# A Mamba mixer kernel: four products of y per half on ScalarE instead of three, and the work between the scans placed at other units

## The chip, the cores and the metric

The kernel runs on one core of a Trainium2 chip. The metric is the device time of one execution, in microseconds (us); the number that stands for a kernel is the median over its runs.

## What is computed

One layer on an image batch of 2 x 512 channels x 4096 tokens, in float32. First a Mamba mixer with a residual, then a mixture of feed-forward experts with a residual. The change is in the mixer alone. Cut to what matters:

```
xz = xn @ in_proj_w.T ; xin, z = split(xz)         # xn: normalized x, 1024 inner channels
xs = silu(causal_conv4(xin) + conv_b)
dt, B, C = split(xs @ x_proj_w.T)                  # 32, 16 and 16 columns
delta = softplus(dt @ dt_proj_w.T + dt_proj_b)
for each token t, channel d and state n (16 states):
    h[d,n] = exp(delta[t,d] * A[d,n]) * h[d,n] + delta[t,d] * xs[t,d] * B[t,n]
    y[t,d] = sum over n of h[d,n] * C[t,n]
out = ((y + xs * D_skip) * silu(z)) @ out_proj_w.T ; x = x + out
```

So y is a sum of 16 products h x C, one for each state.

## The kernel before

**Tiling.** The 8192 tokens go through the mixer in 32 chunks of T = 256 tokens (16 for each image). The 1024 inner channels are 8 tiles of 128 partitions, in two halves of 4 tiles. A *unit* is one state of one half, so a chunk has UNITS = 32 units: units 0 to 15 are half 0 and units 16 to 31 are half 1. Unit u of half h works on state n = u mod 16.

**One unit, on five engines.** ScalarE (ACT) writes the decay `da` into PSUM with four exponentials (`decay`, L959 to L969); there are two slots, so the decay of unit u waits for the scan of unit u - 2. GpSimd (POOL) writes du x B into one of four `dbh` slots (`inject`, L350 to L365), and with it copies out the last column of an earlier unit (`keep_state`). VectorE (DVE) scans in place (`scan`, L1233 to L1239). TensorE (PE) turns h around by eight transposes, four for each of two token groups, into the one buffer `h_tok` (`turn_h`, L542 to L550); it waits until the product of the unit before has been read (`wait_y`). Then VectorE multiplies `h_tok` by C and adds to `y_t`, two instructions (`add_y`, L1241 to L1250). As LAG is 1, VectorE does the product of unit u behind the scan of unit u + 1.

**The states in BEGIN.** For the states n in BEGIN = (0, 11, 14) VectorE does no product. ScalarE writes h_tok x C there by two instructions (`first_y`, L971 to L985): for n = 0 into `y_t`, which begins the sum of that half, for n = 11 and n = 14 into tiles of their own, `y_x`, which the two halves share. `turn_back` (PE, L552 to L569) adds `y_t` and the `y_x` tiles in PSUM, by one transpose for each of the parts, two channel tiles and two token groups, on top of xs x D_skip. A half has two `turn_back`, a chunk four. The `y_x` of half 1 may be written once `turn_back` 1 of half 0 (TB1) has read them.

**What lies between the units.** While chunk k is scanned, the engines prepare chunk k + 1 (input projection `in_tile`, convolution `take_xin`, `make_tap`, `add_tap`, `silu_u`, `x_proj`, `dt_pair` and `soft`, which makes delta, `turn_c` and `take_c`), normalize chunk k + 2 (`token_mean`, `square1`, `rstd1`, `centre1`, `scale1`, `affine`) and finish chunk k - 1 (`gate`, `out_tile`, `take_x2`, `centre2`, `square2`, `rstd2`, `scale2`). `first_decay` and `make_carry` on POOL and `first_exps` on ScalarE carry the state over a chunk's edge; `make_du` makes delta x xs of a half. Each engine's order is written out by hand as a list of "after unit u do this": POOL from L420, PE from L701, ScalarE from L1099, VectorE from L1298. Every engine runs its list strictly in order.

**The ring.** All matmul results but `h_tok` go through `ring`, two PSUM banks used in turn. RING (L69 to L71) gives the order of its users: a user may begin once the one two places before it has been read. `soft` of half 0 reads DT0 and DT1, `soft` of half 1 reads DT2 and DT3, `centre2` reads MEAN2, and `scale1` reads VAR1.

After the mixer the experts follow (L1341 on). They are the same in both kernels.

## Time and profile before

| | |
|---|---|
| median of 3 runs | 5119.6 us (5119.27 to 5131.42) |
| the profiled execution | 5127.43 us, its span in the profile 5125.6 us |
| mixer | from the start to about 3700 us, 32 chunks |
| experts | from about 3700 us to the end |
| busy over the span | PE 93%, DVE 76%, ACT 70%, POOL 66% |
| granted TensorE clock, mean | 0.972 |

Busy time of an engine is the time in which it executes; a share of the whole span averages the mixer, in which VectorE is busy throughout, and the experts, in which it is mostly idle. So the table of shares does not name the bound of the mixer; a view cut to the mixer does. An instruction's duration in the profile includes its start and its end, which overlap those of its neighbours, so the distance from one start to the next is a little shorter than the duration.

### The profile page before, as it was taken

To read this page: it belongs to the slowest core of one execution; us is meant where nothing else is said; L and a number is where in the kernel's file an instruction comes from. 1 tells how busy PE (TensorE), PEld (TensorE's weight loads), DVE (VectorE), ACT (ScalarE), POOL (GpSimd) and SP (SyncE) were. 2 spreads that over 40 slices of the span, in tenths; PEclk is the share of its full clock that TensorE was granted. 3 is DMA by queue.
4 is the path that set the end of the run, shared out by engine and by line. 5 is a ranking of instruction groups with operands and counts; after the bars stand their busy time and mean duration, and the time that the engine had idled before them with its cause. 6 is when DMAs were issued, how large, how long until landed. Compare 5 with 4: busy or idle time off the path is not lost. (4 is left out here: it accounts for less than half of the span.)

```text
span 5125.6 us, 73809 instructions
## 1 busy us (share of the span) xinstructions
PE 4743.5 (93%) x25011; PEld 3928.1 (77%) x25011; DVE 3896.7 (76%) x3682; ACT 3578.0 (70%) x7283; POOL 3394.4 (66%) x3845
## 2 busy tenths in 40 slices
PE   7899999999999999999999999998699999999999
PEld 5777777777777777777777777777588888888887
DVE  4999999999999999999999999999732222222221
ACT  7888888988888898888889888988422222222222
POOL 6999999999999999999999999999410000000000
PEclk8999999999999999999999999999799999999999
DMA  2111111111112111111211111111220101010110
GB/s 95 50 55 56 62 60 55 56 57 56 54 59 65 54 54 59 55 56 58 62 55 56 54 59 55 56 63 50 85 74 25 50 25 50 25 50 25 40 35 17
DMA packets 139310, 272.50 MB, mean 53 GB/s; under 512 B 12561, under 2 KB 46225, under 8 KB 138546
## 3 DMA queue, kind: packets, MB, share of 16 engines
q1 hardware_dynamic: 138936, 267.77, 16.3%
q8 instruction: 203, 3.33, 0.3%
q14 instruction: 171, 1.40, 0.1%
HBM read 216.86 MB, written 50.86 MB: 52 GB/s over the span
## 5 line engine op out<-in xcount | busy, mean ns | idle before, releaser
L361 POOL TENSOR_TENSOR dbh<-du,b_rep 128x1020 f32<-128x1020 f32 x1024 | 2415.2, 2359 | 63.0 <-PE h_tok L548 54.2
L1238 DVE TENSOR_TENSOR_SCAN dbh<-da,dbh 128x1024 f32<-128x1024 f32 x1024 | 2319.3, 2277 | 15.2 <-POOL dbh L364 7.8
L967 ACT ACTIVATE da<-delta,neg_a 128x255 f32<-128x255 f32 x4096 | 1702.8, 468 | 264.3 <-DVE dbh L1238 261.1
L548 PE MATMUL h_tok<-ident,dbh 128*128 128x128 f32 x8192 | 1170.7, 283 | 298.3 <-DVE y_t L1249 275.1
L548 PEld LDWEIGHTS h_tok<-ident,dbh 128*128 128x128 f32 x8192 | 941.9, 144 | 570.6 <-DVE dbh L1238 401.0
L1249 DVE SCALAR_TENSOR_TENSOR y_t<-h_tok,c_tok,y_t 128x512 f32<-128x512 f32 x1664 | 1151.7, 733 | 31.2 <-PE h_tok L548 31.1
L511 PE MATMUL ring<-xn,w_big 128*128 128x256 f32 x4096 | 1031.6, 396 | 8.1 <-ACT xn L869 4.4
L1598 DVE SCALAR_TENSOR_TENSOR g_lo<-g,wf,g_hi 128x512 fp32r<-128x512 f32 x256 | 194.3, 759 | 1068.4 <-ACT g_hi L1559 1068.4
L1555 ACT ACTIVATE g<-h_ps,early 128x512 f32<-128x512 f32 x256 | 176.3, 688 | 1014.4 <-PE h_ps L1503 1014.4
L511 PEld LDWEIGHTS ring<-xn,w_big 128*128 128x128 f32 x4096 | 785.0, 200 | 125.1 <-ACT delta L951 16.0
L325 POOL TENSOR_TENSOR cv<-cv,taps 128x512 f32<-128x512 f32 x384 | 491.3, 1280 | 51.1 <-ACT taps L897 38.9
L580 PE MATMUL ring<-zs,w_out 128*128 128x256 f32 x2048 | 494.6, 380 | 0.0
L580 PEld LDWEIGHTS ring<-zs,w_out 128*128 128x128 f32 x2048 | 375.2, 190 | 43.5
L1516 PE MATMUL acc<-g_hi,w_hi 128*128 128x512 f32 x1024 | 398.5, 389 | 0.5 <-DVE g_lo L1598 0.5
L1516 PE MATMUL acc<-g_lo,w_hi 128*128 128x512 f32 x1024 | 398.4, 389 | 0.0
L1516 PE MATMUL acc<-g_hi,w_lo 128*128 128x512 f32 x1024 | 398.4, 389 | 0.0
L897 ACT ACTIVATE taps<-xin,vec 128x256 f32<-128x256 f32 x768 | 340.8, 506 | 0.1
L1503 PE MATMUL h_ps<-t_hi,w_hi 128*128 128x512 f32 x1024 | 274.8, 390 | 0.9 <-DVE t_lo L1593 0.9
L1503 PE MATMUL h_ps<-t_hi,w_lo 128*128 128x512 f32 x1024 | 274.5, 390 | 0.0
L1503 PE MATMUL h_ps<-t_lo,w_hi 128*128 128x512 f32 x1024 | 273.7, 389 | 0.0
L1503 PEld LDWEIGHTS h_ps<-t_hi,w_hi 128*128 128x128 f32 x1024 | 192.6, 188 | 41.2 <-issue 1.3
L1516 PEld LDWEIGHTS acc<-g_hi,w_hi 128*128 128x128 f32 x1024 | 192.1, 188 | 40.9 <-DVE g_lo L1598 0.9
(124 smaller groups left out, 5177.4 us busy)
## 6 DMA issues: line engine op xcount, KB each, us to landing
b_rep<-b_scr SPq DMA_DIRECT2D x512, 256.0 KB, 3.2
x_t<-in_x SPq DMA_DIRECT2D x32, 512.0 KB, 4.6
x<-in_x SPq DMA_DIRECT2D x32, 512.0 KB, 4.6
x_scr<-x SPq DMA_DIRECT2D x32, 512.0 KB, 4.2
tn_scr<-d SPq DMA_DIRECT2D x32, 512.0 KB, 4.3
tn<-tn_scr SPq DMA_DIRECT2D x32, 512.0 KB, 6.7
x2t<-x_scr SPq DMA_DIRECT2D x32, 512.0 KB, 5.4
out<-x2t SPq DMA_DIRECT2D x16, 1024.0 KB, 5.1
```

What stands on the lines that cost most here:

```text
L325: pool.tensor_tensor(cv[:, d, :], cv[:, d, :], taps[:, j], ALU.add).then_inc(conv_step, 1)
L361: pool.tensor_tensor(slot[:, :, 1:T], du[:, half, :, 1:T], rep, ALU.mult)
L511: mm = pe.matmul(dst[:, tile * T:tile * T + T], w_in[:, kt, m * P:m * P + P], xn[:, kt, :], start=kt == 0, stop=kt == KT - 1)
L548: mm = pe.transpose(h_tok[:, ts, d * P:d * P + P], dbh[:, unit % HS, d, ts * P:ts * P + P], ident[:, :])
L580: mm = pe.matmul(dst[:, (m % 2) * T:(m % 2) * T + T], w_out[:, d, m * P:m * P + P], zs[:, c % 2, d, :], start=False, stop=d == DT - 1)
L897: last = act.activation(taps[:, j, tile, :], xin[:, d, j:j + T], ACT.Copy, scale=vec[:, V_CW + d * TAPS + j:V_CW + d * TAPS + j + 1])
L967: last = act.activation(da[:, unit % DS, d, 1:T], delta[:, k % 2, HT * half + d, 1:T], ACT.Exp, scale=neg_a[:, HT * half + d, n:n + 1])
L1238: dve.tensor_tensor_scan(h, da[:, unit % DS].rearrange("p a t -> p (a t)"), h, 0.0, ALU.mult, ALU.add).then_inc(h_ready, 1)
L1249: dve.scalar_tensor_tensor(acc, h_tok[:, ts, :], c_tok[:, k % 2, ts, n:n + 1], acc, ALU.mult, ALU.add).then_inc(y_added, 1)
L1503: mm = pe.matmul(h_ps[:, f % 4, :], w[:, kt, cols], t[:, parity, kt, :], start=i == 0, stop=i == len(terms) - 1)
L1516: mm = pe.matmul(acc[:, m, :], w[:, f, cols], t[:, f % 2, :], start=f == 0 and i == 0, stop=f == FT - 1 and i == 2)
L1598: dve.scalar_tensor_tensor(g_lo[:, f % 2, :], g[:, f % 2, :], wf[:, f, image:image + 1], g_hi[:, f % 2, :], ALU.mult, ALU.subtract).then_i ...
```

## The change

BEGIN becomes (0, 10, 12, 14). VectorE drops one more product per half, ScalarE does one more, and `y_x` has three tiles instead of two, shared by the halves as before. `turn_back` takes four parts instead of three. TURN_C stands ahead of TB0 in the ring. The work between the units is placed at other units on POOL, PE and ScalarE, and `gate` 0 on VectorE one unit later; the first chunk has the same moves. Nothing moves on the queue of SyncE. The diff, cut to the constants and to the parts of the steady loops that the text speaks of:

```diff
--- before.py
+++ after.py
@@ -37,7 +37,7 @@
 HS = 4
 DS = 2
 LAG = 1
-BEGIN = (0, 11, 14)
+BEGIN = (0, 10, 12, 14)
 BP = 4
 TF = 512
 FCPB = TOKENS // TF
@@ -67,12 +67,12 @@
 TB_GROUP = (TB0, TB1, TB2, TB3)
 
 RING = ((TB2, -1), (XIN0, 1), (TB3, -1), (XIN1, 1), (OUT01, -1), (XIN2, 1), (XIN3, 1), (OUT23, -1), (Z01, 1),
-        (MEAN1, 2), (Z23, 1), (X_PROJ, 1), (MEAN2, -1), (DT0, 1), (DT1, 1), (TB0, 0), (TURN_C, 1), (TB1, 0),
+        (MEAN1, 2), (Z23, 1), (X_PROJ, 1), (MEAN2, -1), (DT0, 1), (DT1, 1), (TURN_C, 1), (TB0, 0), (TB1, 0),
         (Z45, 1), (VAR1, 2), (DT2, 1), (DT3, 1), (Z67, 1), (VAR2, -1))
 RING_FIRST = ((0, MEAN1), (0, VAR1), (0, XIN0), (0, XIN1), (0, XIN2), (0, XIN3), (0, Z01), (1, MEAN1), (0, Z23),
               (0, X_PROJ), (0, DT0), (0, DT1), (0, TURN_C), (0, Z45), (1, VAR1), (0, DT2), (0, DT3), (0, Z67),
               (1, XIN0), (1, XIN1), (1, XIN2), (1, XIN3), (1, Z01), (2, MEAN1), (1, Z23), (1, X_PROJ), (1, DT0),
-              (1, DT1), (0, TB0), (1, TURN_C), (0, TB1), (1, Z45), (2, VAR1), (1, DT2), (1, DT3), (1, Z67))
+              (1, DT1), (1, TURN_C), (0, TB0), (0, TB1), (1, Z45), (2, VAR1), (1, DT2), (1, DT3), (1, Z67))
...
@@ -422,57 +420,55 @@
                 for unit in range(UNITS):
                     if scans:
                         inject(k, unit)
-                    if unit == 1:
+                    if unit == 2:
                         if scans and not first_of_image(k):
                             first_decay(k, 1)
-                    elif unit == 2:
+                    elif unit == 4:
+                        if late:
+                            sum_tokens(k - 2)
+                    elif unit == 5:
+                        if prepare:
+                            keep_tail(k + 1)
+                    elif unit == 6:
                         if scans:
                             make_du(k, 1)
-                    elif unit == 4:
+                    elif unit == 7:
+                        if prepare:
+                            add_tap(k + 1, 0, 0)
+                    elif unit == 9:
+                        if prepare:
+                            add_tap(k + 1, 0, 1)
+                    elif unit == 10:
+                        if prepare:
+                            add_tap(k + 1, 0, 2)
+                    elif unit == 11:
                         if scans:
                             make_carry(k, 1)
-                    elif unit == 8:
-                        if prepare:
-                            add_tap(k + 1, 0, 0)
-                            add_tap(k + 1, 0, 1)
-                    elif unit == 10:
-                        if prepare:
-                            add_tap(k + 1, 0, 2)
-                    elif unit == 12:
-                        if late:
-                            sum_tokens(k - 2)
                     elif unit == 13:
                         if prepare:
                             add_tap(k + 1, 1, 0)
                     elif unit == 14:
                         if prepare:
                             add_tap(k + 1, 1, 1)
+                            add_tap(k + 1, 1, 2)
                     elif unit == 15:
                         if prepare:
-                            add_tap(k + 1, 1, 2)
-                    elif unit == 16:
-                        if prepare:
                             add_tap(k + 1, 2, 0)
-                    elif unit == 17:
+                    elif unit == 18:
                         if prepare:
                             add_tap(k + 1, 2, 1)
-                    elif unit == 18:
+                    elif unit == 19:
                         if prepare:
                             add_tap(k + 1, 2, 2)
-                    elif unit == 19:
+                    elif unit == 20:
                         if prepare:
                             add_tap(k + 1, 3, 0)
-                    elif unit == 20:
-                        if prepare:
                             add_tap(k + 1, 3, 1)
                             add_tap(k + 1, 3, 2)
-                    elif unit == 24:
-                        if normalize:
-                            keep_tail(k + 2)
-                    elif unit == 25:
+                    elif unit == 27:
                         if prepare and not first_of_image(k + 1):
                             first_decay(k + 1, 0)
-                    elif unit == 29:
+                    elif unit == 30:
                         if prepare:
                             make_du(k + 1, 0)
                             make_carry(k + 1, 0)
...
+                    elif unit == 12:
+                        if finish:
+                            out_tile(k - 1, 2, 0)
+                            out_tile(k - 1, 2, 1)
+                            out_tile(k - 1, 2, 2)
                         if prepare:
                             in_tile(k + 1, 6, 1)
-                        if finish:
-                            out_tile(k - 1, 2, 0)
-                    elif unit == 12:
-                        if finish:
-                            out_tile(k - 1, 2, 1)
+                    elif unit == 13:
                         if prepare:
                             in_tile(k + 1, 7, 0)
-                    elif unit == 13:
-                        if finish:
-                            out_tile(k - 1, 2, 2)
+                    elif unit == 14:
+                        if finish:
...
                     elif unit == 22:
                         if finish:
                             token_mean(k - 1, MEAN2, x2)
-                    elif unit == 23:
                         if prepare:
                             dt_pair(k + 1, 0)
                             dt_pair(k + 1, 1)
+                    elif unit == 23:
+                        if prepare:
+                            turn_c(k + 1)
+                    elif unit == 24:
                         if scans:
                             turn_back(k, 0)
-                        if prepare:
-                            turn_c(k + 1)
                     elif unit == 25:
                         if scans:
                             turn_back(k, 1)
...
                     elif unit == 12:
                         if prepare:
                             make_tap(k + 1, 1, 2)
+                        if scans:
+                            first_y(k, 0, 1)
+                        if finish:
+                            take_x2(k - 1, 0)
                     elif unit == 13:
                         if prepare:
                             take_xin(k + 1, 2)
                         if scans:
-                            first_y(k, 0, 1)
+                            first_y(k, 0, 2)
+                    elif unit == 14:
                         if prepare:
                             make_tap(k + 1, 2, 0)
-                    elif unit == 14:
+                    elif unit == 15:
                         if prepare:
                             make_tap(k + 1, 2, 1)
                     elif unit == 16:
-                        if prepare:
-                            make_tap(k + 1, 2, 2)
                         if scans:
-                            first_y(k, 0, 2)
+                            first_y(k, 0, 3)
                     elif unit == 17:
...
                             silu_u(k + 1)
-                    elif unit == 23:
-                        if prepare:
-                            take_z(k + 1, 1)
+                    elif unit == 22:
                         if normalize:
                             square1(k + 2)
+                    elif unit == 23:
+                        if prepare:
+                            take_z(k + 1, 1)
                     elif unit == 24:
                         if prepare:
                             take_xd(k + 1)
                     elif unit == 25:
                         if prepare:
                             soft(k + 1, 0)
-                            take_c(k + 1)
                     elif unit == 26:
-                        if finish:
-                            square2(k - 1)
-                    elif unit == 27:
                         if prepare and not first_of_image(k + 1):
                             first_exps(k + 1, 0)
-                    elif unit == 29:
+                    elif unit == 27:
+                        if prepare:
+                            take_c(k + 1)
+                    elif unit == 28:
                         if scans:
                             first_y(k, 1, 1)
+                        if finish:
+                            square2(k - 1)
+                    elif unit == 30:
                         if prepare:
                             take_z(k + 1, 2)
-                    elif unit == 30:
                         if normalize:
                             rstd1(k + 2)
+                        if scans:
+                            first_y(k, 1, 2)
                     elif unit == 31:
                         if prepare:
                             soft(k + 1, 1)
@@ -1319,7 +1328,7 @@
                     elif unit == 23:
                         if finish:
                             centre2(k - 1)
-                    elif unit == 25:
+                    elif unit == 26:
                         if scans:
                             gate(k, 0)
```

The rest of the diff moves, in the same way, the `in_tile` and `out_tile` pieces of units 2 to 16, `x_proj` and `dt_pair` 2 on PE, and `silu_z` (unit 8 to 7), `first_exps` of half 1 (4 to 7) and `take_xin` 1 (10 to 8) on ScalarE.

## Rows read from the trace of the kernel before

**Rows 1.** Busy time by stretch: from, to, length, then busy us of each engine (instructions), granted clock.

```profile
200.00:3500.00 3300.00, 3029.95 (x17271) 2514.82 (x17270) 3268.89 (x2904) 2937.50 (x6199) 3096.74 (x3516) 0.98 0.18 57
...
3735.00:5100.00 1365.00, 1364.13 (x6019) 1129.25 (x6018) 305.10 (x458) 354.91 (x502) 0.00 (x0) 1.00 0.12 38
```

**Rows 2.** VectorE's waits from 200 to 3500 us: total us, times, longest us.

```profile
DVE y_t L1249 <- PE h_tok L548: 24.2, 19, 1.6
DVE dbh L1238 <- POOL dbh L364: 6.1, 29, 0.5
```

**Rows 3.** Groups by line, 2000 to 2560 us: busy, mean ns of one, idle before.

```profile
L361 POOL TENSOR_TENSOR dbh<-du,b_rep 128x1020 f32<-128x1020 f32 x160 | 377.4, 2359 | 6.6 <-PE h_tok L548 5.4
L1238 DVE TENSOR_TENSOR_SCAN dbh<-da,dbh 128x1024 f32<-128x1024 f32 x160 | 362.5, 2277 | 1.2 <-POOL dbh L364 1.0
...
L1249 DVE SCALAR_TENSOR_TENSOR y_t<-h_tok,c_tok,y_t 128x512 f32<-128x512 f32 x258 | 178.6, 733 | 5.2 <-PE h_tok L548 5.2
...
L984 ACT ACTIVATE y_x<-h_tok,c_tok 128x512 f32<-128x512 f32 x40 | 25.2, 679 | 3.2 <-PE h_tok L548 3.1
```

**Rows 4.** VectorE's timeline, one instruction of two chunks: start us, length us.

```profile
475.07 1.21 DVE L1224 TENSOR_TENSOR x_t<-x_t,ring 128x1024 f32<-128x1024 f32 x1
...
1037.37 1.21 DVE L1224 TENSOR_TENSOR x_t<-x_t,ring 128x1024 f32<-128x1024 f32 x1
```

**Rows 5.** VectorE's timeline: scan 21 of a chunk; a product and a double scan.

```profile
1939.92 2.29 DVE L1238 TENSOR_TENSOR_SCAN dbh<-da,dbh 128x1024 f32<-128x1024 f32 x1 [0.21 <-POOL dbh L364]
...
2037.73 1.39 DVE L1249 SCALAR_TENSOR_TENSOR y_t<-h_tok,c_tok,y_t 128x512 f32<-128x512 f32 x2
2039.04 4.46 DVE L1238 TENSOR_TENSOR_SCAN dbh<-da,dbh 128x1024 f32<-128x1024 f32 x2
```

**Rows 6.** PE's timeline, parts of turn_back 2: y_t, two y_x, y_t again.

```profile
2100.04 0.27 PE L565 MATMUL ring<-ident,y_t 128*128 128x128 f32 x1
...
2100.37 0.27 PE L565 MATMUL ring<-ident,y_t 128*128 128x128 f32 x1
```

**Rows 7.** ScalarE's timeline, units 13 and 14: decay, take_xin, first_y, decay.

```profile
2136.20 1.67 ACT L967 ACTIVATE da<-delta,neg_a 128x255 f32<-128x255 f32 x4 [0.53 <-DVE dbh L1238]
2137.82 1.00 ACT L885 ACTIVATE cv<-ring,vec 128x256 f32<-128x256 f32 x2
...
2139.19 1.26 ACT L984 ACTIVATE y_x<-h_tok,c_tok 128x512 f32<-128x512 f32 x2
2140.33 0.91 ACT L897 ACTIVATE taps<-xin,vec 128x256 f32<-128x256 f32 x2
```

**Rows 8.** ScalarE's timeline, units 30, 31 and 0 of the next chunk.

```profile
2195.47 1.67 ACT L967 ACTIVATE da<-delta,neg_a 128x255 f32<-128x255 f32 x4 [0.62 <-DVE dbh L1238]
...
2197.82 1.66 ACT L967 ACTIVATE da<-delta,neg_a 128x255 f32<-128x255 f32 x4
2199.49 1.28 ACT L945 ACT_TABLE_LOAD   x1
...
2203.18 1.67 ACT L967 ACTIVATE da<-delta,neg_a 128x255 f32<-128x255 f32 x4
```

**Rows 9.** POOL's timeline behind unit 20: inject, two add_tap, the next inject.

```profile
2158.33 2.41 POOL L361 TENSOR_TENSOR dbh<-du,b_rep 128x1020 f32<-128x1020 f32 x1
...
2160.91 2.73 POOL L325 TENSOR_TENSOR cv<-cv,taps 128x512 f32<-128x512 f32 x2
2163.60 2.37 POOL L361 TENSOR_TENSOR dbh<-du,b_rep 128x1020 f32<-128x1020 f32 x1
```

**Rows 10.** Stretches of 4 us at a chunk's edge, columns as in rows 1.

```profile
2084.00:2088.00 4.00, 3.00 (x15) 2.00 (x14) 4.00 (x5) 3.94 (x8) 3.98 (x5) 0.86 0.02 6
2088.00:2092.00 4.00, 4.00 (x10) 2.77 (x9) 4.00 (x4) 3.14 (x6) 3.99 (x7) 0.50 0.16 59
```

**Rows 11.** PE's timeline in units 23 and 24: turn_h, dt_pair 0 and 1.

```profile
2176.41 1.22 PE L548 MATMUL h_tok<-ident,dbh 128*128 128x128 f32 x8 [0.55 <-DVE y_t L1249]
2177.56 1.99 PE L538 MATMUL ring<-xd,w_dt 33*128 33x256 f32 x8
```

197 lines of the change are left out of this document (100 added, 97 removed).

## The prediction

> **What bounds the kernel now.** I read four views. First the busy time by stretch [rows 1]: from 200 to 3500 us VectorE is busy 3268.89 of 3300 us, 99%, while PE has 3029.95, POOL 3096.74 and ScalarE 2937.50. From 3735 us on PE alone is full; that part stays as it is. So the mixer is VectorE's. Then VectorE's waits in the same stretch [rows 2]: 24.2 us for `h_tok`, always before a product, and 6.1 us for POOL's `dbh`; together 30.3 us, which is nearly all that VectorE is idle (31.1). One instruction five chunks apart [rows 4] gives the period: (1037.37 - 475.07) / 5 = 112.46 us a chunk, so the stretch holds 29.3 chunks and a chunk has 30.3 / 29.3 = 1.03 us of VectorE waits. The other engines are idle in a chunk for: PE (3300 - 3029.95) / 29.3 = 9.2 us, POOL 6.9 us, ScalarE 12.4 us. Last the groups and the timeline of VectorE [rows 3, 5]: a scan has 2.28 us, a pair of products takes 1.31 us from start to start (2039.04 - 2037.73), and where ScalarE does the product two scans follow each other, 4.46 us together. What is to be seen: each product taken from VectorE shortens the bound by 1.3 us, and three other engines are close behind.
>
> **VectorE.** Each half loses one pair of products: 2 x 1.30 = 2.60 us a chunk, 32 x 2.60 = 83 us in all. Moving `gate` 0 by one unit costs VectorE nothing; the work is the same. If no new wait arose, this would be the whole effect.
>
> **ScalarE.** Two more pairs a chunk. The same instruction is in the trace at 679 ns [rows 3], and a pair takes 1.14 us from start to start [rows 7]: 2.3 us a chunk against 12.4 idle, which shrink to 12.4 - 2.3 - 2.6 = 7.5. As a sum it is hidden. But ScalarE's order is strict and a decay may begin only when the scan two units before has ended, so it can't work ahead, and two places are tight.
>
> *Units 12 to 14.* The product of unit 12 is put between decay 13 and decay 14, one unit earlier than the others. Take the end of scan 12 as 0. VectorE does product 11 (1.3) and scan 13 (2.2; no product 12) and wants scan 14 at 3.5. The second token group of unit 12 can be turned only after product 11, at 1.3; some 0.5 for four transposes and 0.6 for the product on ScalarE end it at about 2.5; decay 14 takes 1.62 [rows 7] and ends at 4.1 or a little later. I take a wait of 0.6 us. The low bound is 0, as the row of today's unit 13 shows ScalarE even waiting 0.53 for a scan; the high one is 1.4, if the product, tap and `take_x2` pieces of unit 12 make ScalarE later by 0.8.
>
> *Units 30 to 0.* The product of unit 28 comes behind decay 30, with `take_z` 2 and `rstd1`, then decay 31, `soft` of half 1 and decay 0. Today decay 30 starts at 2195.47, decay 0 at 2203.18 and lasts 1.67 [rows 8]: 9.4 us. With the product (1.14) and `take_z`, an instruction of the size of half a pair (0.57), it is 11.1. VectorE needs from the end of scan 28: product 27 1.3, scan 29 2.2, `scale1` 1.1 (same shape as the 1.21 of rows 4), scan 30 2.2, product 29 1.3, scan 31 2.2, together 10.3. Today's slack of 0.9 becomes a wait of 0.8 us. Bounds 0 and 1.5.
>
> **POOL.** Its work is the same. `make_du` moves from unit 2 to 6, `make_carry` from 4 to 11, the taps of units 16 and 17 to 15 and 18, and all nine taps of units 13 to 20 still lie before scan 21. That is where VectorE waits for POOL today, 0.21 us in each chunk [rows 2, 5]: an inject takes 2.58 us and a tap 1.3 us [rows 9], so POOL loses its lead there. Up to scan 21 VectorE does one product less than today and comes 1.3 us earlier. The 0.6 of unit 14 gives half of it back, and the later `first_decay` (units 27 and 2 for 25 and 1) takes waits off POOL. I take 0.3 us more than today, between -0.2 and 1.3.
>
> **PE.** A transpose of `turn_back` takes 0.11 us (three in 0.33 [rows 6]). Four more in each of four `turn_back`: 16 x 0.11 = 1.8 us a chunk. Idle shrinks to 9.2 - 1.8 - 2.6 = 4.8 us. The wait for `h_tok` is 24.2 / 29.3 = 0.83 us a chunk today [rows 2] and lies at the chunk's edge. There PE was busy 3.00 of 4 us, then its granted clock fell to 0.50 (of the levels 1.2 and 2.4 GHz the lower one) [rows 10], and the turn of unit 31 came late. With ScalarE's wait of 0.8 at the same place PE gets time, so part is covered: I take 0.35 less, between -0.83 and +1.2.
>
> **Other moves.** TURN_C ahead of TB0 only exchanges who waits for which bank; `turn_c` now needs DT0 read by `soft`, which comes before VectorE needs `turn_h` of unit 24. SyncE's queue has the same order. The last chunk's tail has four transposes more in each exposed `turn_back`, under 1 us in all. I cost these at nothing; the cover is the 4.8 us that PE keeps, and without it they cost what rival 3 says.
>
> **Sum.** A chunk: -2.60 + 0.6 + 0.8 + 0.3 - 0.35 = -1.25 us. Over 32 chunks -40 us. The profiled execution, 5127.4 us, would be 5087; it lies 7.8 us above the median of the runs, 5119.6, from which the same sum gives **5080 us**, 0.8% less. A measurement of this kernel can tell about 0.3%, 15 us, from no change.
>
> **Rivals.**
>
> 1. *The whole gain comes through.* In the new placement ScalarE and POOL are never late, and waits stay at 1 us a chunk: 5119.6 - 83 = 5036. For it: all four engines still have idle time on average. Against: the two ScalarE chains above, each from rows. A part of it could come from the clock: PE has less idle time, and the fall to 0.50 came behind a stretch with idle time, while in the experts, where PE is full, the clock is 1.00 [rows 1, 10]. TensorE: Matmul & The Clock Gate of the Trainium skill (What's actually happening) says that the default is throttled and that activity releases it. By that rule the 0.83 us of late turns would go too, about 27 us; the trace agrees with it in these rows. Chance 0.17.
>
> 2. *The waits eat the gain.* ScalarE's bounds of 1.4 and 1.5 hold, and POOL adds nothing to them: -2.6 + 2.9 = +0.3 a chunk, about 5125, within 15 us of today. For it: ScalarE's slack is 0.9 us at most at the edge. Chance 0.2.
>
> 3. *PE's order makes it slower.* In the new list `dt_pair` 0 and 1 stand in unit 22, ahead of `turn_h` 23, and `dt_pair` 1 needs the bank of MEAN2, which `centre2` frees behind scan 23 on VectorE. Today they follow `turn_h` 23. From the end of `centre2` PE then has to do one `dt_pair` (half of 1.99) and a turn (1.15) [rows 11], 2.15 us, while VectorE does scan 24 (2.2) and wants product 23. At full clock it just fits; at half clock it takes 4.3 and VectorE waits 2.1. Also from scan 10 to scan 18 VectorE now has a product less while PE has as much to do, up to 0.7. If both came in each chunk: -1.25 + 2.8 = +1.55, 32 x 1.55 = 50, so 5170. It decides from 1.7 us a chunk on. Against: the clock is at half for some 7 us in a chunk and mostly at its edge (0.98 on average [rows 1]). Chance 0.12.
>
> 4. *A product costs ScalarE far more than VectorE.* The new pairs would take up to three times VectorE's 733 ns an instruction, 4.4 us instead of 1.14; both chains above would grow by 3.2 us, -1.25 + 6.4 = +5.15 a chunk, 5284. The rows have the very instruction at 679 ns on ScalarE against 733 on VectorE. Trainium Architecture — The Big Picture of the Trainium skill (The five engines, in one table) warns of ScalarE for simple arithmetic, where VectorE is up to about three times faster per element. By that rule it would be so; the trace contradicts it for 128x512 out of PSUM. Chance 0.01.
>
> **How the numbers follow.** The forecast's own case, -15 to -65 us, has 0.50. With rival 1: faster 0.67, rounded to 0.68 as rival 2 reaches a little below -15. Same 0.19, slower 0.13 (rivals 3 and 4). The range goes down to 5035, rival 1, and up to 5125, rival 2, and leaves out rival 3 and what lies below rival 1.
>
> **What would show it.** In the changed kernel VectorE's products should be 24 pairs a chunk instead of 26, the period near 111.2 us, and `turn_back` should have 16 transposes. Right would be: waits of scans on ScalarE's `da` of 0.6 to 0.8 us at units 14 and 0, which do not exist today; POOL's at unit 21 near 0.5; the waits for `h_tok` below 24 us. Wrong would be: no waits for `da` (rival 1), a wait for POOL above 1.3, or waits for `h_tok` at unit 23 (rival 3). The mean granted clock of the mixer below 0.98 would speak for rival 3, above it for rival 1.

## The result and the profile after

| | before | after |
|---|---|---|
| median | 5120.52 us (10 runs, 5109.28 to 5131.42) | 5133.67 us (10 runs, 5131.61 to 5139.32) |
| the profiled execution | 5127.43 us | 5132.78 us |
| mean granted TensorE clock | 0.972 | 0.979 |

The ratio is 1.0027, with a 95% interval of 1.0019 to 1.0035: 13 us more. The interval leaves out 1, so the changed kernel is the slower one, by little. Of the 83 us that the forecast counted for VectorE's work, and of the 40 us that it kept after the waits, nothing is left.

The page of the changed kernel, its table of busy engines: the work went where it should.

```profile
PE 4735.8 (92%) x25523; PEld 3967.8 (77%) x25523; DVE 3822.7 (75%) x3554; ACT 3657.0 (71%) x7411; POOL 3394.3 (66%) x3845
```

VectorE has 128 instructions fewer and 74 us less work than before, ScalarE as many more and 79 us more. The same stretch as in [rows 1], now of the changed kernel:

```profile
200.00:3500.00 3300.00, 3018.74 (x17699) 2550.01 (x17697) 3194.55 (x2782) 3002.52 (x6297) 3089.39 (x3510) 0.98 0.18 57
```

VectorE (the third busy time) was idle for 31 of 3300 us and is now for 105. ScalarE and POOL are at 91% and 94%. VectorE's waits in that stretch, as in [rows 2]:

```profile
DVE dbh L1247 <- ACT da L964: 54.2, 59, 1.2
DVE dbh L1247 <- POOL dbh L364: 25.9, 29, 1.2
DVE y_t L1258 <- PE h_tok L544: 23.5, 45, 1.0
```

The first row did not exist, the second was 6.1, and the third is what it was. 59 waits for `da` in 29 chunks are two in each. VectorE's timeline in one chunk of the changed kernel shows where they lie. First units 12 to 14 (start, length; the first row is scan 12), behind that unit 18 and unit 21, and last the edge between two chunks:

```profile
2138.58 2.26 DVE L1247 TENSOR_TENSOR_SCAN dbh<-da,dbh 128x1024 f32<-128x1024 f32 x1
2140.76 1.38 DVE L1258 SCALAR_TENSOR_TENSOR y_t<-h_tok,c_tok,y_t 128x512 f32<-128x512 f32 x2
2142.06 2.27 DVE L1247 TENSOR_TENSOR_SCAN dbh<-da,dbh 128x1024 f32<-128x1024 f32 x1
...
2145.20 2.29 DVE L1247 TENSOR_TENSOR_SCAN dbh<-da,dbh 128x1024 f32<-128x1024 f32 x1 [0.87 <-ACT da L964]
...
2159.11 1.41 DVE L1258 SCALAR_TENSOR_TENSOR y_t<-h_tok,c_tok,y_t 128x512 f32<-128x512 f32 x2 [0.26 <-PE h_tok L544]
...
2169.53 2.29 DVE L1247 TENSOR_TENSOR_SCAN dbh<-da,dbh 128x1024 f32<-128x1024 f32 x1 [0.88 <-POOL dbh L364]
```

```profile
2095.52 2.29 DVE L1247 TENSOR_TENSOR_SCAN dbh<-da,dbh 128x1024 f32<-128x1024 f32 x1 [0.77 <-ACT da L964]
...
2098.83 1.41 DVE L1258 SCALAR_TENSOR_TENSOR y_t<-h_tok,c_tok,y_t 128x512 f32<-128x512 f32 x2 [1.02 <-PE h_tok L544]
```

Scan 14 waits for the decay behind ScalarE's product of unit 12, scan 21 for POOL, and scan 0 of the next chunk for `da`: the three places of the forecast. Unit 18's wait was not forecast. Going through VectorE's timeline chunk by chunk (chunks 1 to 30) gives the mean of each wait, in us a chunk (the product in unit 18 is that of unit 17, and the one in unit 0 that of unit 31):

| VectorE at | waits for | before | after |
|---|---|---|---|
| scan 0 | ScalarE's `da` | none | 0.98 |
| product in unit 0 | PE's `h_tok` | 0.70 | 0.54 |
| scan 14 | ScalarE's `da` | none | 0.87 |
| product in unit 18 | PE's `h_tok` | none | 0.27 |
| scan 21 | POOL's `dbh` | 0.25 | 0.93 |
| products in units 24, 25 | PE's `h_tok` | 0.11 | 0.02 |
| all waits | | 1.05 | 3.61 |
| period of a chunk | | 112.35 | 112.63 |
| period less waits | | 111.30 | 109.02 |

So a chunk lost 2.28 us of VectorE's work and gained 2.56 us of waits. That is +0.28 a chunk, 9 us over 32, against 5 us between the two profiled executions and 13 us between the medians. The profiled execution of before is one of its slower runs: its runs spread over 22 us, those of the changed kernel over 8.

Both kernels have two kinds of chunks, told apart by the wait for PE in unit 0:

| chunks 1 to 30 | before | after |
|---|---|---|
| without that wait | 16 chunks, 111.5 us, of it 0.37 us of waits | 14 chunks, 111.8 us, 3.31 us of waits |
| with it | 14 chunks, 113.3 us, 1.84 us of waits | 16 chunks, 113.4 us, 3.88 us of waits |

The changed kernel is not faster in either kind. So the late turn at the edge, which the next rows show together with a fall of the clock, is not what took the gain: the waits for `da`, for POOL and for PE in unit 18 take it in the undisturbed chunks too.

ScalarE's timeline at units 12 to 14 of the same chunk (decay 13, two pieces of `take_xin`, the product of unit 12, decay 14):

```profile
2139.22 1.66 ACT L964 ACTIVATE da<-delta,neg_a 128x255 f32<-128x255 f32 x4
2140.81 1.00 ACT L882 ACTIVATE cv<-ring,vec 128x256 f32<-128x256 f32 x2
2141.71 0.59 ACT L885 ACTIVATE xin<-ring 128x512 f32<-128x512 f32 x1
2142.35 1.26 ACT L981 ACTIVATE y_x<-h_tok,c_tok 128x512 f32<-128x512 f32 x2
2143.50 1.66 ACT L964 ACTIVATE da<-delta,neg_a 128x255 f32<-128x255 f32 x4
```

PE's turn of unit 12, in the same chunk:

```profile
2141.62 1.22 PE L544 MATMUL h_tok<-ident,dbh 128*128 128x128 f32 x8
```

Decay 13 begins with no idle time before it, where unit 13 of before had 0.53 [rows 7], so ScalarE has no time to spare here. That costs it next to nothing, though. The wait runs along a chain over three engines. Counted from the end of scan 12 (means of chunks 1 to 30, which differ by 0.01 us at most), VectorE ends product 11 at 1.30, PE ends the turn of the second token group at 2.01, ScalarE starts on that group at 2.10, decay 14 lasts from 2.67 to 4.33, and scan 14, for which VectorE is ready at 3.50, starts at 4.37. ScalarE ends `take_xin` at 1.47, 0.05 us after PE has turned the first group, so a ScalarE without any debt could have been 0.1 us earlier at most.

The edge on PE (matmuls of `turn_h`, of `in_tile`, of `turn_h`) and its clock in stretches of 4 us, columns as in [rows 1]:

```profile
2088.12 1.15 PE L544 MATMUL h_tok<-ident,dbh 128*128 128x128 f32 x8 [1.41 <-ACT y_x L981]
...
2092.07 3.68 PE L507 MATMUL ring<-xn,w_big 128*128 128x256 f32 x8 [0.88 <-ACT delta L948]
2095.58 1.04 PE L544 MATMUL h_tok<-ident,dbh 128*128 128x128 f32 x8
```

```profile
2084.00:2088.00 4.00, 2.71 (x17) 2.21 (x15) 4.00 (x5) 3.50 (x9) 3.79 (x5) 1.00 0.00 0
2088.00:2092.00 4.00, 3.06 (x16) 2.25 (x16) 4.00 (x4) 3.97 (x8) 3.98 (x7) 1.00 0.21 70
2092.00:2096.00 4.00, 3.93 (x12) 3.16 (x13) 3.23 (x3) 3.45 (x7) 1.71 (x3) 0.57 0.17 45
```

PE stands still for 1.41 us because it waits for ScalarE's new product of unit 28 and for 0.88 us more until `soft` has read a bank of the ring. Then the granted clock is 0.57 in the next 4 us, so mostly at its lower level (1.2 instead of 2.4 GHz), and eight matmuls that take 1.89 us elsewhere take 3.68. The product of unit 31, which stands behind scan 0, pays for it with the 1.02 us above. The forecast thought that ScalarE's wait would cover PE at this place. In truth ScalarE's product is one of the things that PE now waits for there.

### The profile page after: what moved, and what is told of

The parts are those of the page before. It is cut to its first block and busy times, and to the rows that moved or that the text cites. A ratio compares the mean times of both kernels' runs of the same rounds, so it can differ in the third digit from the quotient of the medians.

```text
span 5131.0 us, 74768 instructions
## 1 busy us (share of the span) xinstructions
PE 4735.8 (92%) x25523; PEld 3967.8 (77%) x25523; DVE 3822.7 (75%) x3554; ACT 3657.0 (71%) x7411; POOL 3394.3 (66%) x3845
## 5 line engine op out<-in xcount | busy, mean ns | idle before, releaser
L544 PE MATMUL h_tok<-ident,dbh 128*128 128x128 f32 x8192 | 1155.2, 281 | 278.4 <-DVE y_t L1258 221.8
L1258 DVE SCALAR_TENSOR_TENSOR y_t<-h_tok,c_tok,y_t 128x512 f32<-128x512 f32 x1536 | 1063.1, 732 | 28.4 <-PE h_tok L544 28.0
L507 PEld LDWEIGHTS ring<-xn,w_big 128*128 128x128 f32 x4096 | 768.2, 196 | 147.1 <-ACT delta L948 39.8
L981 ACT ACTIVATE y_x<-h_tok,c_tok 128x512 f32<-128x512 f32 x384 | 241.3, 679 | 45.6 <-PE h_tok L544 42.1
L561 PE MATMUL ring<-ident,y_x 128*128 128x128 f32 x1536 | 231.4, 273 | 0.0
```

The costliest lines, as they stand in the source:

```text
L507: mm = pe.matmul(dst[:, tile * T:tile * T + T], w_in[:, kt, m * P:m * P + P], xn[:, kt, :], start=kt == 0, stop=kt == KT - 1)
L544: mm = pe.transpose(h_tok[:, ts, d * P:d * P + P], dbh[:, unit % HS, d, ts * P:ts * P + P], ident[:, :])
L981: act.activation(dst[:, ts, :], h_tok[:, ts, :], ACT.Copy, scale=c_tok[:, k % 2, ts, n:n + 1]).then_inc(y_begun, 1)
L1258: dve.scalar_tensor_tensor(acc, h_tok[:, ts, :], c_tok[:, k % 2, ts, n:n + 1], acc, ALU.mult, ALU.add).then_inc(y_added, 1)
```

## The experiments

Four sets of four kernels, each set on one chip and beside runs of the kernel before. Ratios are to the kernel before of the same set. "Waits" are means over chunks, worked out as in the table above; `0 da` is scan 0 waiting for ScalarE, `14 PE` the product in unit 14, behind scan 14, waiting for PE, `21 POOL` scan 21 waiting for POOL. The kernel before read 5127.2 us in the first set, 5120.28 in the second, 5122.22 in the third and 5123.07 in the fourth. A difference to the changed kernel, which was measured in none of them, goes across sets, between which the kernel before itself differs by up to 7 us.

### First set: the products and the moves apart

**Products alone.** The four products in the placement of before; only `first_y` stands where the change has it.

```diff
-BEGIN = (0, 11, 14)
+BEGIN = (0, 10, 12, 14)
```

> The kernel before with BEGIN = (0, 10, 12, 14) and the two added products per chunk at the units of the change; nothing else is moved. Theory A (each added product opens a wait of VectorE on ScalarE or POOL where ScalarE and POOL are tight; the moves neither help nor hurt much): waits for da at units 14 and 0 of 0.8 to 1.2 us, POOL at unit 21 of 0.9 or more, 5120 to 5145 us. Theory B (the moves are what costs; the products alone would bring their 2.6 us a chunk): about 5045 to 5080 us, with waits of 1 us a chunk as before.

Measured: 5237.69 us, ratio 1.0213 (1.0197 to 1.0228). Waits: 0 da 0.81, 0 PE 1.81, 14 da 3.74, 16 PE 0.42, POOL next to nothing; period 115.77. VectorE's waits of that kernel, and then ScalarE's timeline and PE's at unit 12:

```profile
DVE dbh L1246 <- ACT da L967: 131.4, 56, 3.8
DVE y_t L1257 <- PE h_tok L548: 64.5, 53, 2.3
```

```profile
2193.84 0.60 ACT L888 ACTIVATE xin<-ring 128x512 f32<-128x512 f32 x1
2196.59 1.26 ACT L984 ACTIVATE y_x<-h_tok,c_tok 128x512 f32<-128x512 f32 x2 [2.15 <-PE h_tok L548]
...
2198.54 1.66 ACT L967 ACTIVATE da<-delta,neg_a 128x255 f32<-128x255 f32 x4
```

```profile
2194.49 0.70 PE L578 MATMUL ring<-x,ident 128*128 128x256 f32 x2 [0.83 <-ACT xin L888]
2195.02 1.03 PE L580 MATMUL ring<-zs,w_out 128*128 128x256 f32 x4
2195.89 1.04 PE L548 MATMUL h_tok<-ident,dbh 128*128 128x128 f32 x8
```

ScalarE stands still for 2.15 us before the product of unit 12, for PE has a piece of `out_tile` ahead of the turn, and that piece waits for the bank of XIN2. Decay 14 is behind the product, so VectorE waits 3.74 us. Both theories missed, by 90 us and more. The added products need moves.

**Moves alone.** The placement of the change with the three products of before.

```diff
-BEGIN = (0, 10, 12, 14)
+BEGIN = (0, 11, 14)
```

> The changed kernel with BEGIN = (0, 11, 14) again, so three products per half on ScalarE, all moves and the new ring order kept. Theory A: VectorE does 2.6 us more a chunk and its waits fall back to 0.5 to 1.3 us a chunk: 5115 to 5130 us. Theory B: the waits of the changed kernel (3.6 us a chunk) stay and 2.6 us of products come on top: about 5200 us, at least 5150.

Measured: 5187.46 us, 1.0118 (1.0101 to 1.0135). Waits: 0 PE 0.85, 14 PE 1.20, 18 PE 0.27, 4 PE 0.12, POOL 0.02; period 114.35. The time is near theory B's, but with 2.48 us of waits a chunk and not 3.6: the wait at unit 14 is now one for PE.

**Four products in one half only.** Both in the placement of the change. First half 0 alone, then half 1 alone.

```diff
-BEGIN = (0, 10, 12, 14)
+BEGINS = ((0, 10, 12, 14), (0, 11, 14))
```

> The changed kernel with four products in half 0 and three in half 1. Theory A: the wait for da at unit 0 (0.98 us a chunk) goes, those at unit 14 (0.87) and for POOL at unit 21 (0.93) stay: from the changed kernel's 5133.7 +1.3 us a chunk for the product and -1.06 for the wait, about 5141 us (5130 to 5150). If the edge wait comes from the moves and not from the product of unit 28, it stays and the time is near 5175.

Measured: 5137.28 us, 1.0019 (1.0010 to 1.0029). Waits: 14 da 0.87, 18 PE 0.27, 21 POOL 0.94, 4 PE 0.28; none for `da` at 0; period 112.74. As theory A has it.

```diff
-BEGIN = (0, 10, 12, 14)
+BEGINS = ((0, 11, 14), (0, 10, 12, 14))
```

> The changed kernel with three products in half 0 and four in half 1. Theory A: the wait at unit 14 goes (0.87), that for POOL at unit 21 falls to about 0.25, and the edge wait (0.98) stays: 5133.7 + 41 - 31 x 1.7, about 5122 us (5110 to 5135). If POOL's wait at unit 21 comes from POOL's moves and not from VectorE being earlier, it stays at 0.9 and the time is near 5145.

Measured: 5182.2 us, 1.0104 (1.0089 to 1.0120). Waits: 0 da 0.78, 0 PE 1.48, 14 PE 1.20, 18 PE 0.27, POOL 0.02; period 114.35. A miss: 60 us above the expected 5122.

What follows: in the changed placement the kernel takes 5187 us with three products in both halves, 5137 with four in half 0 and 5182 with four in half 1, all in this set; with four in both it took 5134, in its own. Against the kernel before, the moves alone cost 60 us, the products alone 110, both together 13. The fourth product of half 0 is worth 50 us, more than its 42 us of VectorE work; the sum of the waits stays the same (2.48 and 2.46), and where the other 8 us come from was not found. The fourth product of half 1 is worth 5 us with three in half 0, and nothing that these runs can tell with four: the ratio goes from 1.0019 to 1.0027. With it the two waits in unit 0 are 0.98 and 0.54, without it 0.09 in all. And POOL's wait is there only with four products in half 0 (0.94 and 0.93 against 0.02).

### Second set: the products at other units

**Unit 12's product behind decay 14**, so that scan 14 has nothing to wait for on ScalarE.

```diff
                     elif unit == 13:
                         if prepare:
                             take_xin(k + 1, 2)
+                    elif unit == 14:
                         if scans:
                             first_y(k, 0, 2)
-                    elif unit == 14:
```

> The changed kernel with ScalarE's product of unit 12 (half 0) behind decay 14 instead of behind decay 13; nothing else. Theory A (the waits of a half are coupled: POOL is short up to scan 21, so what one wait gives back the other takes): the wait for da at unit 14 (0.87 us) goes, the wait for POOL at unit 21 grows from 0.93 to about 1.8 us, the time stays, 5128 to 5140 us. Theory B (each wait is a price of its own): unit 14's wait goes and POOL's stays at 0.9, 31 x 0.95 = 29 us less, about 5104 us.

Measured: 5162.24 us, 1.0087 (1.0070 to 1.0104). Waits: 14 PE 0.70 in place of 14 da, 24 PE 0.41 new, 0 da 1.06, 0 PE 0.83, 21 POOL 1.00; granted clock 0.967; period 113.57. Both theories missed: it took 28 us more than the changed kernel. In this placement a later product on ScalarE frees `h_tok` later, PE turns unit 13 later, and VectorE's product in unit 14 waits for that.

**Half 0 with (0, 7, 12, 14)**, unit 7's product behind decay 9 and unit 12's behind decay 14; **half 1 with (0, 10, 11, 14)**, unit 27's behind decay 29, so that nothing is added between decay 30 and decay 0; and **both**.

```diff
-BEGIN = (0, 10, 12, 14)
+BEGINS = ((0, 7, 12, 14), (0, 10, 12, 14))
```

> The changed kernel with the products of half 0 on ScalarE at states 0, 7, 12, 14 instead of 0, 10, 12, 14: that of unit 7 behind decay 9, where ScalarE's list is empty, that of unit 12 behind decay 14. POOL is last held back by its four slots at the inject of unit 13, and VectorE now does one product more behind that point than in the changed kernel. Theory A: no wait at unit 14, POOL's wait at unit 21 back to about 0.3 us as before the change: 31 x (0.95 + 0.65) = 50 us less than 5134, 5075 to 5095 us. Rival (POOL's total work, not its place, limits half 0): POOL's wait grows to 1.8 us and the time stays near 5134.

Measured: 5142.24 us, 1.0043 (1.0028 to 1.0057). Waits: 9 da 0.77, 14 PE 0.70, 18 PE 0.27, 21 POOL 0.48, 0 da 1.15, 0 PE 0.14; period 112.72. The wait at unit 14 became one for PE, POOL's wait halved, and the time is 47 us above theory A's range.

```diff
-BEGIN = (0, 10, 12, 14)
+BEGINS = ((0, 10, 12, 14), (0, 10, 11, 14))
```

> The changed kernel with the products of half 1 on ScalarE at states 0, 10, 11, 14 instead of 0, 10, 12, 14, so that ScalarE does the third behind decay 29, where its list is empty, and not behind decay 30 in the chain that leads over soft to decay 0. Theory A: the wait for da at unit 0 (0.98 us a chunk) goes, 31 x 1.06 = 33 us less, 5095 to 5105 us. Rival (PE's late turn at the edge takes its place): the waits for h_tok at unit 0 rise from 0.54 to 1.5 us and the time stays above 5120.

Measured: 5126.1 us, 1.0012 (1.0002 to 1.0021). None for `da` at 0; 29 PE 0.47, 4 PE 0.36, 24 PE 0.23 and 0 PE 0.11 in its place; 14 da 0.87, 18 PE 0.27 and 21 POOL 0.93 as they were. Period 112.30. The rival has the time right, but the waits for PE arise at other units than it said.

```diff
-BEGIN = (0, 10, 12, 14)
+BEGINS = ((0, 7, 12, 14), (0, 10, 11, 14))
```

> Both moves of products together, half 0 at 0, 7, 12, 14 and half 1 at 0, 10, 11, 14. Theory A: the gains add up, 5134 - 50 - 33 = 5051 us (5040 to 5075), faster than the kernel before by over 1%. If only one of them holds: 5085 to 5105.

Measured: 5135.18 us, 1.0030 (1.0019 to 1.0041). Waits: 9 da 0.78, 14 PE 0.70, 29 PE 0.55, 21 POOL 0.48, four smaller ones for PE; period 112.70. The gains do not add up: 60 us above theory A's range.

What follows: the wait at scan 0 can be removed whole, by 0.98 us a chunk, 31 us in all, and some 8 us come of it, across sets. Here a wait taken away at one place comes back in part at the next tight one.

### Third set: one load lightened at a time

**A combined placement**: half 0 with (0, 8, 12, 14), half 1 as in the second set, and the last `out_tile` piece of unit 12 moved to unit 13 on PE.

```diff
-BEGIN = (0, 10, 12, 14)
+BEGINS = ((0, 8, 12, 14), (0, 10, 11, 14))
```

> From the changed kernel: the products of half 0 on ScalarE at states 0, 8, 12, 14 (that of unit 8 behind decay 10 and its tap, that of unit 12 behind decay 14), those of half 1 at 0, 10, 11, 14, and out_tile(k - 1, 2, 2) on PE moved from unit 12 to unit 13. Theory A (waits are local: ScalarE's at unit 9 came from silu_z right ahead, PE's at unit 14 from 3.9 us of pieces in unit 12): no wait at units 9 and 14, 0.3 at 18, 0.5 to 1.0 for POOL at 21, 1.2 at the edge, 5085 to 5110 us, faster than the kernel before. Theory C (the four engines are so near each other that each wait taken away comes back on another): 5120 to 5140 us again, whatever is moved.

Measured: 5128.95 us, 1.0013 (1.0004 to 1.0022). No wait at 14, 9 or 0; 21 POOL 1.46, 29 PE 0.76, 24 PE 0.61, 18 PE 0.37; period 112.53. The waits at 9 and 14 are gone as theory A has it, the time is theory C's.

**POOL adds half of each tap**, so the convolution of the other tokens is left out.

```diff
-                pool.tensor_tensor(cv[:, d, :], cv[:, d, :], taps[:, j], ALU.add).then_inc(conv_step, 1)
+                pool.tensor_tensor(cv[:, d, 0:T // 2], cv[:, d, 0:T // 2], taps[:, j, :, 0:T // 2], ALU.add).then_inc(conv_step, 1)
```

> The changed kernel with POOL's twelve additions of taps over half of the tokens only (the convolution of the other half of the tokens is left out of the sum), so POOL has some 7 us less a chunk. Theory A: the wait for POOL at unit 21 (0.93 and 0.08) goes and nothing takes its place: 5100 to 5108 us. Theory C: another engine's wait takes its place, 5125 to 5135 us.

Measured: 5120.1 us, 0.9996 (0.9987 to 1.0006). POOL's wait is gone, and the time is 14 us under the changed kernel's, between the two theories; 14 da 0.87 and 0 da 0.91 stand, 0 PE has grown from 0.54 to 0.84 and 24 PE 0.27 is new.

**State 12 without a product**, on any engine; y lacks that state.

```diff
-BEGIN = (0, 10, 12, 14)
+BEGINS = ((0, 10, 14), (0, 10, 14))
+SKIP = 12
```

> The changed kernel with the products of state 12 left out altogether (y lacks that state): VectorE as in the changed kernel, ScalarE with 2.3 us and PE with 1.8 us less a chunk, that is, what the saving of VectorE would bring if nobody paid for it. Theory A: the waits for da at units 14 and 0 (1.85 together) go, POOL's at 21 grows to about 1.8: 5095 to 5110 us. If ScalarE and PE are not what pays: still 5125 or more. If all comes through: 5040 to 5060.

Measured: 5129.58 us, 1.0018 (1.0009 to 1.0027), clock 0.965. Waits: 0 da 0.30, 0 PE 0.72, 14 PE 0.70, 24 PE 0.43, 21 POOL 0.74. So even with the contested product gone VectorE waits at unit 14, now for PE's turn of unit 13, and the chunk is hardly shorter (112.55).

**`out_tile` with half of its matmuls**, so the output lacks half of the channels.

```diff
-                for d in (2 * part, 2 * part + 1):
+                for d in (2 * part + 1,):
```

> The changed kernel with every second matmul of the output projection left out (out_tile does one of its two d; half of the channels are missing in the output), so PE has 16 x 0.43 = 6.9 us less a chunk. Theory A: the waits for h_tok at units 0, 18 and 24 (0.83 a chunk) go, those for da and POOL stay: 5105 to 5115 us. Rival (an idler PE is granted the lower clock more often, and is late again where the work is dense): the granted clock of the mixer falls below 0.97 and the time stays at 5125 or more.

Measured: 5129.07 us, 1.0014 (1.0005 to 1.0024), clock 0.976. PE is busy 2870 us of the 3300 instead of 3019. Only the wait of unit 18 goes; 21 POOL grows to 1.28 and 0 PE stays, 0.61. The time is 14 us above theory A's range, and the low clock of the rival did not come either.

### Fourth set: PE at the edge, and all at once

**Less PE work at the edge**: the last two tiles of `in_tile` (m = 14, 15) with half the matmuls in the changed kernel, then the same in the kernel before.

```diff
-                for kt in (2 * part, 2 * part + 1):
+                for kt in ((2 * part, 2 * part + 1) if m < 14 else (3 * part,)):
```

> The changed kernel with half of the matmuls of the last two input tiles (in_tile 14 and 15) left out, so PE has 1.7 us less to do in units 29 and 30. Theory D (part of what both kernels lose is PE's late turn at the chunk's edge, 1.0 us or more in each chunk whose edge falls into a stretch at the lower clock): the waits for h_tok at unit 0 go, every chunk takes the 111.7 us of the undisturbed ones instead of a mean of 112.6, 5133 - 27 = 5106 us (5100 to 5115). Theory C (something holds the mean period at 112.3 to 112.7 us whatever is relieved): 5125 or more.

Measured: 5161.85 us, 1.0077 (1.0063 to 1.0091), clock 0.959 against 0.979. The stretch of [rows 1] and VectorE's waits of that kernel:

```profile
200.00:3500.00 3300.00, 3031.01 (x17335) 2558.85 (x17334) 3177.24 (x2763) 2980.17 (x6241) 3070.54 (x3485) 0.95 0.18 56
```

```profile
DVE dbh L1247 <- ACT da L964: 54.3, 58, 1.2
DVE y_t L1258 <- PE h_tok L544: 36.4, 73, 1.2
DVE dbh L1247 <- POOL dbh L364: 26.5, 29, 1.2
```

Over the whole run PE has 256 matmuls fewer than the changed kernel, eight a chunk, and is busy for 38 us more. The granted clock of the stretch is 0.95 where it was 0.98, and the waits for PE are 36.4 us instead of 23.5. The wait at the edge did go, 0 PE from 0.54 to 0.08, as theory D has it. But two others came, 4 PE 0.56 and 24 PE 0.31 (0.02 before), and the period is 113.42. Two stretches of PE in this kernel, units 23 and 24 and units 2 to 4 of the next chunk, and VectorE's products behind them:

```profile
2076.00:2080.00 4.00, 2.82 (x13) 1.90 (x12) 4.00 (x5) 2.67 (x5) 4.00 (x4) 1.00 0.09 30
2080.00:2084.00 4.00, 4.00 (x17) 3.17 (x16) 3.08 (x3) 3.18 (x5) 1.38 (x4) 0.50 0.13 39
...
2116.00:2120.00 4.00, 2.54 (x23) 2.14 (x21) 4.00 (x6) 4.00 (x10) 3.52 (x5) 1.00 0.46 172
2120.00:2124.00 4.00, 3.67 (x13) 2.82 (x11) 4.00 (x4) 3.68 (x10) 4.00 (x8) 0.62 0.50 160
```

```profile
2082.73 1.60 DVE L1258 SCALAR_TENSOR_TENSOR y_t<-h_tok,c_tok,y_t 128x512 f32<-128x512 f32 x2 [0.82 <-PE h_tok L544]
...
2126.51 1.41 DVE L1258 SCALAR_TENSOR_TENSOR y_t<-h_tok,c_tok,y_t 128x512 f32<-128x512 f32 x2 [1.20 <-PE h_tok L544]
```

In chunks 1 to 30 the clock is at its lower level for 10.2 us a chunk, where the changed kernel has 3.6. There 16 falls begin in units 30 and 31 and 15 in unit 24; here 22 begin in units 30 and 31, 24 in unit 24, which last longer, and 21 in units 2 and 3, where the changed kernel has none. A cut of PE's work made the kernel 28 us slower (by the ratios, 26).

> The same leaving out in the kernel before. Theory D: its waits for h_tok at unit 0 (0.70 us a chunk) go, every chunk takes 111.5 us, 5120 - 25 = 5095 us (5090 to 5105), so the fast chunks of the kernel before stay 0.25 us shorter than those of the changed kernel. Theory C: 5115 or more.

Measured: 5102.21 us, 0.9961 (0.9947 to 0.9974), clock 0.971; POOL 0.26 and 25 PE 0.09 are nearly all its waits; period 111.63. As theory D has it. In the kernel before the same cut takes the edge's wait for PE away, 0.70 us a chunk by the table, 22 us in all, and 21 us come of it. There a single wait was removed and its whole price was paid out, although the clock is at its lower level for as long as before (5.9 us a chunk against 5.7).

**All relieved**: the next kernel of this set with both cuts, the taps of POOL and the `in_tile` of PE.

> h1_combined with all reliefs at once: POOL's taps halved (units 13 to 20 hold them in the order of the kernel before, one a unit), the last two input tiles halved, dt_pair 0 and 1 behind turn_h 23. Its products are those of the changed kernel in number. Theory A: only small waits are left (unit 18, 29), 109.0 us of VectorE plus about 1 a chunk, 5045 to 5065 us. Theory C: above 5110.

Measured: 5056.65 us, 0.9871 (0.9858 to 0.9885). As theory A has it. The stretch:

```profile
200.00:3500.00 3300.00, 3039.24 (x17797) 2571.35 (x17796) 3254.81 (x2838) 3052.10 (x6421) 2961.17 (x3583) 0.98 0.18 58
```

VectorE is back at 3255 us, and the period is 110.34. That is 66 us below before. Of these the kernel before would get 21 by the cut on PE alone, as just seen, and its wait for POOL is worth 8 at most (0.25 a chunk; the kernel before was not run with fewer taps). Some 37 us are left for the four products in their newer placement: the work taken from VectorE comes through as time, by nearly half, when the others keep up.

**A placement for use**, with all the work in it: the combined placement of the third set, the taps of units 14, 14, 15 at 14, 15, 17, and `dt_pair` 0 and 1 behind `turn_h` 23 again, as in the kernel before.

```diff
                     elif unit == 22:
                         if finish:
                             token_mean(k - 1, MEAN2, x2)
+                    elif unit == 23:
                         if prepare:
                             dt_pair(k + 1, 0)
                             dt_pair(k + 1, 1)
-                    elif unit == 23:
-                        if prepare:
                             turn_c(k + 1)
```

> h1_combined, complete, with POOL's taps one a unit (units 14, 15, 17 for 14, 14, 15, since POOL's lead over VectorE falls from 4.6 to 1.0 us between units 14 and 16, where it waits for ScalarE's tap) and dt_pair 0 and 1 behind turn_h 23. Theory A: POOL's wait at unit 21 falls from 1.46 to below 1.0, PE's at unit 24 (0.61) goes, 5129 - 31 x 1.0 = 5098 us (5085 to 5112), faster than the kernel before. Theory C: 5118 or more.

Measured: 5110.45 us, 0.9976 (0.9967 to 0.9986). Its stretch and VectorE's waits:

```profile
200.00:3500.00 3300.00, 3063.01 (x17812) 2596.83 (x17811) 3214.32 (x2797) 3010.26 (x6343) 3108.52 (x3535) 0.97 0.18 57
```

```profile
DVE y_t L1266 <- PE h_tok L550: 45.1, 79, 0.8
DVE dbh L1254 <- POOL dbh L367: 35.5, 30, 2.3
DVE dbh L1254 <- ACT da L969: 4.5, 17, 0.4
```

As theory A has it in time, though POOL's wait fell less. The waits for `da` are 4.5 us instead of 54.2, and the 0.61 of unit 24 is gone, which was `dt_pair` 1 waiting for `centre2` ahead of a turn. POOL's wait is 1.18 a chunk and now the largest. It is 0.24% under the kernel before and 0.5% under the changed one: four products a half are worth 13 us in this placement, and not 83.

## Why the prediction was wrong

The forecast was 5080 us with a range of 5035 to 5125. The time was 5133.67, outside it, on the side of rival 2. The bound of the mixer, the places of the waits for `da` and for POOL, and their mechanism were right. What failed is the sum: the terms for POOL, for PE, for ScalarE at unit 12 and for VectorE were all too favourable, by 0.38, 0.37, 0.27 and 0.32 us a chunk, and the one for ScalarE at the edge by 0.18.

**VectorE, -2.60 a chunk.** Right as to work: 24 pairs a chunk instead of 26, and 74 us less busy time over the run. Of the period 2.28 came. The rest is that a wait costs more than its row. Neighbouring instructions of VectorE overlap (a pair of products is 1.39 us long, and the scan starts 1.31 us after it [rows 5]), and a wait loses that 0.08. Summed over chunks 1 to 30 the overlaps fell from 7.86 to 7.19 us a chunk; four instructions less account for 0.32 of it, and the other 0.35 goes with the waits, of which the changed kernel has 4.6 a chunk instead of 1.6.

**ScalarE at units 12 to 14, +0.6.** The place and the mechanism were right, the size was 0.87. The chain was mis-sized, and most of it on PE: "some 0.5 for four transposes" was 0.71 from the end of product 11 to the end of the second group's turn, then 0.09 until ScalarE starts and 0.04 from decay 14 to the scan. The high bound's reason, that the tap, the product of unit 10 and `take_x2` make ScalarE late, is not it: they cost 0.1 at most.

**ScalarE at the edge, +0.8.** Right, with 0.98 against none before. The chain from decay 30 to the end of decay 0 was forecast at 11.1 us. In the trace of the changed kernel it is 11.0 (the first and the last decay of these rows):

```profile
2084.47 1.67 ACT L964 ACTIVATE da<-delta,neg_a 128x255 f32<-128x255 f32 x4 [1.11 <-DVE dbh L1247]
2087.30 1.26 ACT L981 ACTIVATE y_x<-h_tok,c_tok 128x512 f32<-128x512 f32 x2
...
2093.82 1.67 ACT L964 ACTIVATE da<-delta,neg_a 128x255 f32<-128x255 f32 x4
```

**POOL, +0.3.** The most mis-sized term: 0.68 more than before. The step that failed is that POOL's new order was put at nothing, as its work is the same, and that only VectorE's earlier arrival was counted. The traces have it the other way round (means of chunks 1 to 30, from the start of scan 11). VectorE is ready for scan 21 at 32.20 us before and at 32.23 after, no earlier at all, for the waits of units 14 and 18 have eaten the product. POOL starts inject 13 at -2.11 and -2.22, but ends inject 21 at 32.35 before and at 33.06 after. Its work between is the same, and it stands idle for 0.74 us where it was 0.14: 0.31 in unit 15 for ScalarE's tap (the row below), 0.14 in unit 14 and 0.29 in unit 20, where taps follow directly on one another. The distance from the end of an inject to the start of its scan is 4.6 us at unit 14, 2.94 at 15, 0.97 at 16 and 0.10 at 21; before it was 2.96 at 16. The run with POOL lightened prices the wait at 14 us.

```profile
2146.07 1.28 POOL L325 TENSOR_TENSOR cv<-cv,taps 128x512 f32<-128x512 f32 x1 [0.30 <-ACT taps L894]
```

**PE, -0.35.** It was -0.16 at the edge, -0.09 in units 24 and 25 and +0.27 at unit 18, which I had only as part of rival 3 ("up to 0.7"): +0.02 in all. In the kernel before, 0.11 of the wait lay in unit 25 and not at the edge, where the forecast had all of it. That ScalarE's wait covers PE at the edge was the wrong way round, as the rows of the edge show.

**Moves at nothing.** This step was wrong as a step. The moves alone cost 60 us. The new placement fits four products and the old one three; no part of this change could be costed by itself.

**The sum.** The net waits were forecast at 0.6 + 0.8 + 0.3 - 0.35 = 1.35 us a chunk. They were 2.56, and 0.32 of the work's gain was missing with them. That is rival 2's outcome, waits that eat the gain, by another road: it had 2.9 from ScalarE alone, and the trace has 1.85 from ScalarE, 0.68 from POOL and next to nothing from PE. Rival 2's own sum, +0.3 a chunk, is 5129 us and not the 5125 that the prediction took as its upper bound; 5133.67 lies above both.

**The rivals.** Rival 1, the whole gain, did not happen, and the clock did not hold at the edge. With all relieved, nearly half of that gain came. Rival 3's wait exists, on PE:

```profile
PE ring L534 <- DVE d L1276: 34.2, 29, 1.2
```

`dt_pair` 1 waits 1.18 us for `centre2` in every chunk. In the changed kernel VectorE hardly notices (0.02 at unit 24); in the combined placement it waits 0.61 there. The 7 us at half clock that rival 3 took for a chunk of the kernel before were 5.7. Rival 4 is excluded: the product on ScalarE has the length that it had. The chance of 0.2 for rival 2 was too small. Its argument in the prediction, a slack of 0.9 us at most at the edge, was known, and there were four such places.

**What stays open.** How much of the loss is the clock is known only so far: the chunks without a late product at the edge lost the gain as well. In the cuts the two cannot be split, as each moved both. Why so many placements with other waits end at a period of 112.3 to 112.7 us was not found. Whether the clock at the edge would hold with extra matmuls there was not tried.

## What to carry to other kernels

Where several engines are over 90% busy and each runs a strict order with only a few buffers of lead, an engine's idle sum says little: here 12 us of it on ScalarE and 7 us on POOL did not keep either off the path. Read the slack at each place where a chain crosses engines, and count the lost overlap of each new wait. A work list placed by hand and the products it was placed for are one design, so try them together. In the changed kernel a single relief mostly moved a wait: none brought more than 14 us, and one cost 28, while the newer placement with both cuts, on POOL and on PE, brought 77. In the kernel before, where one wait stood nearly alone, a single relief paid its whole price. Moving work in a strict order is not free even where the amount stays: POOL was 0.7 us late at its tight place by its order alone.

## What the hardware showed unexpectedly

Less work on PE made a kernel slower. With eight matmuls a chunk fewer the granted clock of the stretch fell from 0.98 to 0.95 and the time rose by 28 us. At the edge of the changed kernel the clock falls behind PE's idle times of 1.41 and 0.88 us, and the same eight matmuls take 1.89 us at one level and 3.68 at the other. In the rows shown PE had been busy for 3.06, 2.82 and 2.54 of 4 us before the clock fell.

How much work PE has does not decide by itself. A larger cut in the changed kernel, half of `out_tile`, left the clock at 0.976 against 0.979 and its time at the lower level at 3.8 us a chunk against 3.6, and the same cut as here in the kernel before left it at 0.971 against 0.972 and saved 21 us. What made the falls in units 2, 3 and 24 come with this cut was not tried. That activity releases the throttle and idleness brings it back is what TensorE: Matmul & The Clock Gate of the Trainium skill says (What's actually happening); the rows at the edge agree with it.
